# An adjacency built in 17 ranges of 384 destinations instead of 13 of 512, with a stepped table of first numbers

**Trace summary.** The page is one execution under the profiler, slowest core; times in us unless marked ns, Lnnn a source line. Parts: engine busy times, 40 slices in busy tenths (PEclk is TensorE's granted clock), DMA queues, the critical chain, the costliest instruction groups (busy, mean ns, idle before and its releaser), DMA issues. The chain is left out here.

```text
span 4664.2 us, 94148 instructions
## 1 busy us (share of the span) xinstructions
PE 3721.2 (80%) x20637; PEld 2566.2 (55%) x20638; DVE 2962.6 (64%) x11952; ACT 2204.1 (47%) x6957; POOL 1546.3 (33%) x1256
## 2 busy tenths in 40 slices
PE   5788854888989999779889867877778777777774
PEld 3377742233334444334534557777777777777764
DVE  8999967998888888710300356565656566565655
ACT  2188862566778788610200333443434344434444
POOL 0088842000000000000200145555555565555550
PEclk8855555999999999889999988888889898888896
DMA  2011130001112222178488444434343343444441
GB/s 45 1 15 14 15 70 15 32 40 64 72 78 92 94 96 96 65 263 304 150 302 304 151 122 112 119 114 117 115 115 117 113 120 112 118 113 119 112 118 42
DMA packets 276477, 498.31 MB, mean 107 GB/s; under 512 B 92440, under 2 KB 192943, under 8 KB 276255
## 3 DMA queue, kind: packets, MB, share of 16 engines
q1 hardware_dynamic: 209922, 347.11, 22.4%
q0 software_dynamic: 66336, 149.10, 12.0%
HBM read 391.18 MB, written 104.89 MB: 106 GB/s over the span
## 5 line engine op out<-in xcount | busy, mean ns | idle before, releaser
L1706 POOL DMA_INDIRECT xs<-edge_table,ea_row_stage x1088 | 1087.1, 999 | 773.6 <-issue 524.3
L1891 PE MATMUL ea_psa<-xs,slot_dst 128*128 128x129 f32 x3264 | 550.8, 310 | 230.5 <-issue 228.5
L1804 DVE TENSOR_TENSOR agg_t<-agg_t,ea_psa 128x129 f32 x816 | 229.6, 281 | 715.6 <-remote 704.3
L1891 PEld LDWEIGHTS ea_psa<-xs,slot_dst 128*128 128x128 f32 x3264 | 498.4, 221 | 297.5 <-issue 288.5
L1257 PE MATMUL a_agg_ps<-a_adj_ring,parts 128*128 128x512 f16 (+1 forms) x2548 | 523.6, 369 | 45.4 <-DMA a_adj_ring<-adjacency 45.4
L1926 ACT ACTIVATE slot_dst<-ea_onehot,ea_mask 128x128 f32<-128x128 f16 x1632 | 536.0, 399 | 13.2
L1056 PE MATMUL ab_agg_ps<-ab_adj_stage,parts 128*128 128x512 f16 x1911 | 533.2, 389 | 0.0
L1880 PE MATMUL ea_psz<-parts,ea_onehot_t 128*128 x2176 | 365.7, 314 | 124.3 <-issue 106.0
L441 POOL DMA_INDIRECT records<-both_parts,record_row x98 | 356.7, 3640 | 291.2 <-ACT both_parts L467 269.2
L1920 ACT ACTIVATE ea_mask<-ea_dot,b 128x4 f32<-128x4 f32 x408 | 121.3, 297 | 680.0 <-DVE slot_src L1831 445.0
L1129 ACT ACTIVATE ab_src_off<-iota,ab_neg_src 128x128 f16<-128x128 f16 x712 | 282.3, 396 | 310.0 <-issue 140.8
(11 more groups left out here) (391 smaller groups left out, 6491.4 us busy)
## 6 DMA issues: line engine op xcount, KB each, us to landing
a_adj_ring<-adjacency SPq DMA_DIRECT2D x182, 896.0 KB, 4.6
ea_low_rows<-low_rows SPq DMA_DIRECT2D x411, 128.0 KB
adjacency<-ab_adj_stage SPq DMA_DIRECT2D x91, 512.0 KB, 2.6
adjacency<-ab_adj_stage SPq DMA_DIRECT2D x91, 384.0 KB, 2.3
ea_near_rows<-near_rows SPq DMA_DIRECT2D x137, 128.0 KB
xs<-edge_table,ea_row_stage POOLq DMA_INDIRECT x1088
edge_table<-vx SPq DMA_DIRECT2D x12, 512.0 KB, 2.9
ea_row_stage<-row_columns SPq DMA_DIRECT2D x272, 2.0 KB
```

The lines of the kernel that those rows point to most:

```text
L1706: nc.gpsimd.indirect_dma_start(got[:, h, g, k, 0:ROW], None, m.table, bass.IndirectOffsetOnAxis(ap=row_s[:, h, g, k:k + 1], axis=0)).then_ ...
L1891: ins = nc.tensor.matmul(psa[:, g, k // 2, 0:AW], hot_m[:, g, k, :], what, start=k % 2 == 0, stop=k % 2 == 1)
```

**Timings so far.**

- time, median of 3: 4649.36 us
- the profiled execution: 4665.91 us, span 4664.2 us, mean granted clock 0.857
- one-hot steps of the build (L1024: first, middle, last): 637, 1218, 637
- subtraction from the destinations (L1045): x13, 1894 ns median
- 1700 to 1800 us, late ranges: busy: PE 95.83, VectorE 83.49, ScalarE 83.82 us of 100
- 1800 to 1900 us, late ranges: busy: PE 91.51, VectorE 86.73, ScalarE 82.28 us of 100

**Task.**

```python
dst = (6250 * uniform(200000) ** 2.0)            # src is uniform over the 6250 nodes
deg = maximum(segment_sum(ones, dst, 6250), 1)
norm = deg ** -0.5
x = LN(x + relu(segment_sum(((x @ W) * norm)[src], dst) * norm + bias))      # layer 0
x = LN(x + x @ Wself.T + b + segment_sum((x @ Wneigh.T)[src], dst) / deg)    # layer 1
x = LN(x + relu((x + segment_sum(x[src], dst)) @ W1 + b1) @ W2 + b2)         # layer 2
x = LN(x + edge_attention(x, src, dst))                                      # layer 3
```

**Patch.** A range has 384 destinations: there are 17 ranges and 833 cells, and every cell has its first, middle and last steps as before. The destinations are no longer rewritten. The number that VectorE adds to the axis before it compares was a constant of the tile; it is now read from a column of a table of 49 numbers, which gets 384 added at the beginning of each range. That addition waits for the last one-hot of the range before. The same constant sets the width of the matmuls, of ScalarE's copies, of the stores and of the loads in the aggregation passes. The last range of a pass has 128 destinations to multiply in both kernels.

```diff
@@ -26,7 +26,7 @@
 BLOCKS = -(-N_EDGES // (P * K))
 CC = BLOCKS * K
 ROWS = 2 * SCP + P
-DB = 512
+DB = 384
 NB = -(-NP // DB)
 NQ = NB * NT
 LEAST = 3
@@ -926,7 +926,7 @@
     sb = lambda n, s, d: ctx.enter_context(nc.sbuf_tensor(n, s, d))
     m.first_chunk = sb("first_chunk", [P, NT + 1], F32)
     m.groups = sb("group_steps", [1, NQ // 7 + 1, 8], I32)
-    m.ends = sb("group_ends", [1, 128], I32)
+    m.ends = sb("group_ends", [1, 136], I32)
 
 
 def sort_edges(nc, m, src, dst):
@@ -987,8 +987,9 @@
         s_hot_f, s_hot_m, s_hot_l, s_used_m, s_taken = (
             [sem(f"{n}{k}") for k in range(TG)] for n in ("hot_first", "hot_middle", "hot_last", "used_middle", "taken"))
         neg_src = sb("neg_src", [P, 2 * SCP], F32)
+        begins = sb("window_begins", [P, NT], F32)
         off_src = sb("src_off", [P, TG - ACT_FROM, 3, P], F16)
-        s_neg = sem("neg")
+        s_neg, s_begins = sem("neg"), sem("begins")
         s_src_f, s_src_m, s_src_l, s_off_f, s_off_m, s_off_l = (
             [sem(f"{n}{k}") for k in range(TG)] for n in ("src_first", "src_middle", "src_last", "off_first", "off_middle", "off_last"))
         HALVES = ((0, 4), (4, TG))
@@ -1013,6 +1014,10 @@
                 steps = list(two[a * (TG + 1):(a + 1) * (TG + 1)])
                 row[g + a] = steps[0:TG] + [count(eng, steps[TG])]
 
+        @block.gpsimd
+        def _(gp):
+            nc.gpsimd.iota(begins[:, :], pattern=[[SPAN, NT]], base=-DB, channel_multiplier=0, allow_small_or_imprecise_dtypes=True).then_inc(s_begins, 1)
+
         @block.vector
         def _(dve):
             with when(dve, m):
@@ -1021,14 +1026,20 @@
                     c = nc.s_assert_within(c, 0, 2 * SCP - 1, skip_runtime_bounds_check_because="a cell begins at most at SC, and takes at most SC steps")
                     if k < ACT_FROM:
                         nc.vector.tensor_scalar(src[:, k, :], m.iota128h[:, :], m.slot_src[:, bass.ds(c, 1)], None, ALU.is_equal)
-                    return nc.vector.tensor_scalar(dst[:, k, :], m.iota512[:, :], float(t * SPAN), m.slot_dst[:, bass.ds(c, 1)], ALU.add, ALU.is_equal)
+                    return nc.vector.tensor_scalar(dst[:, k, :], m.iota512[:, :], begins[:, t:t + 1], m.slot_dst[:, bass.ds(c, 1)], ALU.add, ALU.is_equal)
 
                 nc.vector.tensor_scalar(neg_src[:, :], m.slot_src[:, :], -1.0, None, ALU.mult).then_inc(s_neg, 1)
+                dve.wait_ge(s_begins, 1)
+                dve.sem_inc(s_hot_l[TG - 1], 1)
                 with dve.Fori(0, NB) as b:
                     row = {}
                     for g in range(NG):
                         if g % 2 or g == 0:
                             two_rows(dve, row, b * NG + (g + g % 2), g + g % 2)
+                        if g == 0:
+                            dve.wait_ge(s_hot_l[TG - 1], b * NG + 1)
+                            nc.vector.tensor_scalar(begins[:, :], begins[:, :], float(DB), None, ALU.add).then_inc(s_v, 1)
+                            dve.wait_ge(s_v, b + 1)
                         shift, begin, end = row[g + 1], row[g][TG], row[g + 1][TG]
                         dve.wait_ge(s_used_f, b * NG + (g + 1))
                         for k in range(TG):
@@ -1041,19 +1052,13 @@
                         for k in range(TG):
                             hots(k, g * TG + k, shift[k] + end, src_l, dst_l).then_inc(s_hot_l[k], 1)
 
-                    dve.wait_ge(s_hot_l[TG - 1], b * NG + NG)
-                    nc.vector.tensor_scalar(m.slot_dst[:, :], m.slot_dst[:, :], -float(DB), None, ALU.add).then_inc(s_v, 1)
-                    dve.wait_ge(s_v, b + 1)
-                nc.vector.tensor_scalar(m.slot_dst[:, :], m.slot_dst[:, :], float(NB * DB), None, ALU.add).then_inc(s_v, 1)
-                dve.wait_ge(s_v, NB + 1)
-
         @block.tensor
         def _(pe):
             with when(pe, m):
                 def multiply(k, t, start=False, stop=False):
 
                     for r in range(parts):
-                        ins = nc.tensor.matmul(agg_ps[:, :], lhs(r, t), stage[:, k, :], start=start and r == 0, stop=stop and r == parts - 1)
+                        ins = nc.tensor.matmul(agg_ps[:, 0:DB], lhs(r, t), stage[:, k, :], start=start and r == 0, stop=stop and r == parts - 1)
                     ins.then_inc(s_mult, 1)
                     return ins
 
@@ -1065,7 +1070,7 @@
                         pe.wait_ge(s_hot_f[k], n)
                         if k >= ACT_FROM:
                             pe.wait_ge(s_src_f[k], n)
-                        ins = nc.tensor.matmul(ps[:, k, :], src_f[:, k, :], dst_f[:, k, :], start=True, stop=False)
+                        ins = nc.tensor.matmul(ps[:, k, 0:DB], src_f[:, k, :], dst_f[:, k, :], start=True, stop=False)
                         if t is not None and k < EARLY:
                             multiply(k, t + k, start=opens and k == 0)
                     ins.then_inc(s_used_f, 1)
@@ -1074,12 +1079,12 @@
                             pe.wait_ge(s_hot_m[k], i)
                             if k >= ACT_FROM:
                                 pe.wait_ge(s_src_m[k], i)
-                            nc.tensor.matmul(ps[:, k, :], src_m[:, k, :], dst_m[:, k, :], start=False, stop=False).then_inc(s_used_m[k], 1)
+                            nc.tensor.matmul(ps[:, k, 0:DB], src_m[:, k, :], dst_m[:, k, :], start=False, stop=False).then_inc(s_used_m[k], 1)
                     for k in range(TG):
-                        pe.wait_ge(s_hot_l[k], n)
+                        pe.wait_ge(s_hot_l[k], n + 1 if k == TG - 1 else n)
                         if k >= ACT_FROM:
                             pe.wait_ge(s_src_l[k], n)
-                        nc.tensor.matmul(ps[:, k, :], src_l[:, k, :], dst_l[:, k, :], start=False, stop=True).then_inc(s_full, 1)
+                        nc.tensor.matmul(ps[:, k, 0:DB], src_l[:, k, :], dst_l[:, k, :], start=False, stop=True).then_inc(s_full, 1)
                         if t is not None and k < TG - EARLY:
                             multiply(EARLY + k, t + (EARLY + k), stop=closes and k == TG - EARLY - 1)
 
@@ -1160,11 +1165,11 @@
                         if parts:
                             act.wait_ge(s_mult, n * TG + (k + 1))
                         act.wait_ge(s_full, n * TG + (k + 1 + TG))
-                        nc.scalar.activation(stage[:, k, :], ps[:, k, :], ACT.Copy, accum_out=col(m.out_deg, n * TG + k)).then_inc(s_taken[k], 1)
+                        nc.scalar.activation(stage[:, k, :], ps[:, k, 0:DB], ACT.Copy, accum_out=col(m.out_deg, n * TG + k)).then_inc(s_taken[k], 1)
 
                 def sums(b):
                     act.wait_ge(s_mult, b * NT + (NT + TG))
-                    nc.scalar.activation(m.agg_t[:, bass.ds(b * DB, DB)], agg_ps[:, :], ACT.Copy).then_inc(s_copied, 1)
+                    nc.scalar.activation(m.agg_t[:, bass.ds(b * DB, DB)], agg_ps[:, 0:DB], ACT.Copy).then_inc(s_copied, 1)
 
                 def window(b, of_previous, more=True):
```

**Estimate beforehand.** Range 0 was VectorE-bound, later ranges TensorE-bound, then limited near 58 us by VectorE and ScalarE. Build 1137 against 1131 us, 10 for waits, 3 for comparisons, perhaps 3 less for passes: 4662 us forecast, range 4605 to 4715.

**Effect.** Run time went up by 3.2%.

The changed kernel took 4801.71 us (median of 8 runs, 4796.14 to 4808.72) against 4649.36 us before (median of 8 runs as well). The ratio is 1.0323, 95% interval 1.0307 to 1.034: slower by 3.2%, outside the predicted range.

A forecast was written before the change was run, and what follows sets the result against it.

The forecast's parts named there:

- the duration of the one-hot: VectorE in the build: from 347 ns at 512 elements and 249 at 128, a one-hot of 384 should take 314 ns.
- ScalarE's floor: Late build ranges: ScalarE busy 52 us plus 6 us of issue gaps, so about 58 us a range instead of 68.
- The 10 us that the prediction had added for waits: Build: 10 us added for waits among three engines that would be equally loaded.
- The count of steps: Build: one-hot steps estimated to grow from 2492 to about 2970, with cells from 637 to 833.
- The ranges at the beginning: Build: range 0 to cost 160 us, the next four 86, 70, 65 and 60 us.
- The aggregation passes: Passes multiplying the same 6272 columns: no change, perhaps 3 us less, with 2% fewer bytes.
- The idle at the end of a range: VectorE in the build: some of 4.8 us of idle at each range's end would remain, giving about 55 us together.
- The direction, slower: Whole kernel: slower by over 0.2%, chance 0.50; within 0.2%, 0.16.
- 6 us for the build: Build: 1137 us forecast against 1131 before, with twelve ranges at the floor of 58 us each.
- the threshold comparisons ahead of it: Comparisons ahead of the build: to grow by some 3 us.
- The way to the other side: Late range 54 us, build about 1075 us, kernel 4600 us; faster by over 0.2% had chance 0.34.

**Why the prediction was wrong.**

**The main cause.** The changed kernel took 4801.71 us instead of 4649.36 because the one-hots became dearer and more numerous at once. (A one-hot of the destinations is the comparison by which VectorE marks, for up to 128 edges, which column of the range each one belongs to.) The table in place of a constant gives VectorE a second operand to read from SBUF in each of 2968 one-hots. With only the constant put back (384 wide, 17 ranges, the table still stepped but unread) the kernel took 4718.45 us: 83 us of the loss are this operand (88 by the ratios to the kernel before, 1.0323 and 1.0134, as the two were timed apart). The other part is the ranges: with 17 ranges and nothing else changed (constants, destinations rewritten) the kernel took 4741.34 us against 4654.14 on that chip, 87 us more. Stepping a table instead of rewriting gives back 4741.34 - 4718.45 = 23 us. These three steps lead from one kernel to the other, so that they add up to the whole loss is no check of them, and their sizes depend on the order. With 13 ranges the table and its stepping together cost 4686.64 - 4654.14 = 33 us, and with 17 ranges and ScalarE relieved of its row sums the operand alone cost 4780.29 - 4627.14 = 153 us.

**The step that failed: the duration of the one-hot.** The prediction concluded from the durations at 512 and 128 elements that a one-hot of 384 takes 314 ns. That is right for the old instruction: with the constant its median was 315 to 316 ns. But the change also alters the instruction, and the durations used for the line were those of the old form. The new form measured 371 ns. Start to start, it holds VectorE for 0.29 us instead of 0.23, and at 512 wide 0.32 instead of 0.26: about 0.06 us an instruction, whatever the width. The narrowing gained 0.03 us, so the new one-hot is dearer than the old one, and there are 19% more. VectorE was forecast to need about 55 us for a late range and was busy for 60: 190.67 us of 200, or 95% of 63.1 us. The Trainium skill, "ScalarE: Activation LUTs", section "What ACT_TABLE_LOAD costs", says of ScalarE that each per-partition operand read through a pointer adds about 93 ns to an instruction; no run here varied that on ScalarE, but on VectorE the runs measured the like, about 60 ns.

**The second miss: ScalarE's floor.** The prediction held that ScalarE would be as tight as VectorE and a late range would take 58 us. The mechanism was right and the size was short: with the constant put back, a late range took 61.4 us. ScalarE's busy part was forecast at 52 us and measured 166.51 / 200 x 61.4 = 51 us. Its idle time was taken as 6 us and was 10: only the largest cause was counted, and not the waits within its pairs of source one-hots, and the gap between groups came to 25.8 / 23 = 1.1 us for each of seven groups in a range. Twelve ranges of 3.4 us more are 41 us; range 3, forecast at 65 us, took 75.9 us and adds 11. The 10 us that the prediction had added for waits cover a part of this: with the constant the kernel took 64 us more than before, where 13 were forecast. That ScalarE held the late ranges is shown: TensorE waited 34.3 us of 200 for it and it waited 2.3 us for TensorE, and without its row sums a late range fell to 56.4 us and the ratio to the kernel before from 1.0134 to 1.0011. In the kernel with the table the same edit gained nothing (1.0348 against 1.0323), since VectorE is the limit there.

**What was right.** The count of steps, about 2970, was 2968. The ranges at the beginning, bound by VectorE, were forecast at 160, 86 and 70 us and took 161, 90 and 72 us with the constant. The aggregation passes did not move: the second takes 261.4 us before and 262.8 us after. The idle at the end of a range went from 1.9 + 4.8 us to about 1.9 us in all. The direction, slower, was right, but the size was not: forecast 13 us, measured 152. More than half of the loss comes from the price of an instruction that was not in the forecast; the rest, 64 us with the constant put back, had the sign of the forecast.

**Terms and sums.** The terms as written, 6 us for the build, 10 for waits, 3 for the threshold comparisons ahead of it and 3 less for the passes, add up to 16 us and not 13. The 3 us for the comparisons had no row behind them, and nothing of them shows: the build starts at 801.9 us before and at 800.0 after. Both are too small to matter.

**The way to the other side** was a late range of 54 us, with ScalarE's gaps as slack only, and a build of 1075 us. By the prediction's own ranges (160, 281 for the next four, twelve of 54) that would be 1089 us. With the constant and ScalarE relieved of its row sums, a late range reached 56.4 us and the kernel was level with the one before (1.0011), which still makes its row sums. So even with the second operand and ScalarE's floor gone, 17 ranges were not faster. What the kernel before takes without row sums was not measured.

**Why 17 ranges lose by themselves.** A late range has at least three steps a cell whatever its width. Per destination it costs 69.0 / 512 = 0.135 us before and 61.4 / 384 = 0.160 us with 384 and the constant, since two of the three engines gain less than the width. For 25% fewer elements VectorE's one-hot goes from 0.26 to 0.23 us, ScalarE's copy goes from 602 to 501 ns, and the source one-hots of both stay as they are. Only TensorE's matmul follows the width: 261.59 / 1274 = 0.205 us against 262.76 / 1667 = 0.158 us in the second aggregation pass.

**What to carry to other kernels.**

When a change replaces a constant by an operand in memory, the instruction is a new one: take its duration from an instruction of that form, or treat it as unknown and price it times its count. A setup cut once in a range (here from 6.7 to 1.9 us) is lost at once if it adds 60 ns to some 175 instructions of that range (10 us) on the engine that sets the pace. And before narrowing the pieces, add up each engine's fixed share per piece, gaps between groups included: the engine that is second today may be the next limit, as ScalarE was here once the constant was back.

**What the runs showed of the hardware.**

A VectorE comparison of 16-bit elements with one constant and one per-partition operand held the engine for 0.26 us at 512 elements and 0.23 at 384 (start to start), which is 0.03 us for 128 elements. The source one-hot, 128 elements with the per-partition operand and no constant, held it for 0.16 us. A second per-partition operand in place of the constant added 0.06 us at 384 and at 512 alike. The Trainium skill, "VectorE: DVE Perf Modes", section "The perf-mode tier table (the rule you actually need)", has `tensor_scalar` on bf16 in SBUF in the mode of four elements a cycle; by an estimate from the 0.96 GHz that the page gives, 128 elements take 0.03 us, and the trace agrees for the f16 elements here. The added time is equal at both widths, so the second operand didn't cost the mode.

The recorded duration of such instructions is a poor measure of their cost: with the table and no row sums, late one-hots averaged 404 to 416 ns against 371 in the changed kernel, yet VectorE's busy time an instruction was the same (186.87 / 789 and 190.67 / 804, both 0.237 us), and from start to start the one-hot took 0.29 us in both.
